# Base places of nodes without incoming edges: one row of each dense edge table, or 512 equal rows

## The chip, the cores and the metric

The kernel runs on one core of a Trainium2 chip. The metric is the device time of one execution in microseconds (us), as the median of several runs. The core has five engines with a queue of instructions each: PE (TensorE, matrix products), DVE (VectorE), ACT (ScalarE), POOL (GpSimd) and SP (SyncE, which here only issues DMAs), and 16 DMA engines that all queues share.

## The reference

A graph network over 100,000 nodes of 128 float32 features and 50,000 edges, sorted by target. Four layers follow each other, each as `x = layernorm(x + layer(x))`:

```python
# L0: two SAGE convolutions
h = relu(mean(x[src] -> dst) @ W_l1 + x @ W_r1 + b1)
y = mean(h[src] -> dst) @ W_l2 + h @ W_r2 + b2
# L1: h = relu(x @ W1 + b1);  y = relu(relu(h @ W_self + mean(h[src] -> dst) @ W_neigh + b) @ W2 + b2)
# L2: max over relu(x @ W_pool + b)[src] -> dst, norm, relu; then a mean over h[src] -> dst
# L3: attention over the edges with a softmax per target, then a feed-forward part
```

`mean(v[src] -> dst)` is a segment mean: each target node gets the mean of its edges' source rows. A node that is no edge's target has an empty segment: its mean, or maximum, is 0.

## The kernel before, in words

Nodes and edges are worked in units of 512 rows (UNIT), as 128 partitions with G = 4 rows each: 196 units of nodes and 98 units of edges, so EP = 98 x 512 = 50,176 edge places. Segment sums are scans along the sorted edges; the last edge of a target holds the finished value.

The intermediate results of the edges stand in dense tables R2, R3, R4 and R5 in HBM, one row for each edge place. A layer needs, for each edge, the aggregate of its source node. That is a row of R at the place of the source's last incoming edge. For a source without incoming edges it is a base row behind the edges' rows, at index EP, which holds what an empty segment gives (a bias, or zeros). Where each source's row stands is found once. Table T1 has 132 columns for each node, 128 for the aggregate and 4 for the place. At the start all of T1 is filled from the tile `fill1` with zeros and with EP as place (L352, by ACT's DMAs at L294 and L464). The first phase, `hop_first_phase`, scatters the aggregate and the place of each target's last edge over that (L679). `edges_l0_phase` gathers T1 at each edge's source (L646), and copies the place column to `src_place` (L946). From then on, `gather_index` (L692) takes the gather indices `idx_g` from `src_place`.

The phases in order, each a block in which all five queues run their own loops, and each ended by a meeting of the engines:

- `hop_first_phase`: gathers x, scatters T1; SP and ACT also fill T45 and T23. SP first stores the base rows of the four tables (L761).
- `edges_l0_phase`: gathers T1 at the sources. No scatter.
- `hop_l0_phase`: gathers R2 through `src_place` (L670), scatters T23 (L679), and does the nodes' work for layer 0.
- `edges_l1_phase`: gathers R3 through `src_place` (L646), no scatter. PE, ACT and DVE work off each edge unit in a pipeline of 20 steps; SP stores `xb_e`, `xb_t` (from `edges_xt`) and R4 (from `edges_rows`).
- `hop_l2_phase`: gathers R4, scatters T45, and does the nodes' work for layer 1.
- `layer_2_phase`: gathers R5 (L1652) and does the nodes' work for layer 2.
- `attention_phase` and `final_phase`: gather xa through `target_idx`, not through `src_place`; no R table.

Each gather of a unit is four indirect DMAs of POOL, each of 128 rows of 512 B (528 B from T1), so 392 for each phase. The order of the work is written out in the loops; a semaphore for each buffer slot says when it may be used again. In `edges_l0_phase` eight slots of rows can be in flight, in the later ones four.

Of the kernel before, what the change touches and what calls it, by code (L numbers as in the profile page):

```python
# [6 lines left out]
I32 = mybir.dt.int32  # L7
# [5 lines left out]
P = 128  # L13
D = 128
# [108 lines left out]
def build(nc, x_in, src_in, dst_in, type_in, w, out):  # L123
    ctx = ExitStack()
    with ctx:
# [3 lines left out]
        def sem(name):  # L129
            return ctx.enter_context(nc.semaphore(name))  # L130
# [26 lines left out]
        def dram(name, shape, dt=F32):  # L157
            return nc.dram_tensor(name, shape, dt, kind="Internal").ap()
# [5 lines left out]
        T1 = dram("T1", [NP, T1W])  # L164
        T23 = dram("T23", [NP, 2 * D])
        T45 = dram("T45", [NP, 2 * D])
        R2, R3, R4, R5 = (dram(f"R{k}", [EP + P, D]) for k in (2, 3, 4, 5))
        src_t = dram("src_t", [E_UNITS, P, UNIT])
        acc_e = dram("acc_e", [EP, D])
        xa_e = dram("xa_e", [EP, D])  # L170
# [80 lines left out]

        early = ExitStack()
        row_place = early.enter_context(nc.sbuf_tensor("row_place", [P, ROWS], F32))
        fill1 = early.enter_context(nc.sbuf_tensor("fill1", [P, G, T1W], F32))
        fill23 = early.enter_context(nc.sbuf_tensor("fill23", [P, G * 2 * D], F32))
        fill45 = early.enter_context(nc.sbuf_tensor("fill45", [P, G * 2 * D], F32))
# [6 lines left out]
        with ExitStack() as sub:  # L263
# [18 lines left out]
                sem("o_pad"), sem("o_copied"), sem("o_loaded"), sem("o_dve"), sem("o_sum"), sem("o_flag"))  # L282


            o_at, o_zeros = sem("o_at"), sem("o_zeros")
            o_keys, o_keys_used, o_step, o_ranked, o_column, o_put = (
                sem("o_keys"), sem("o_keys_used"), sem("o_step"), sem("o_ranked"), sem("o_column"), sem("o_put"))
            with nc.Block() as block:
                @block.scalar
                def _(act):  # L290

                    act.wait_ge(o_zeros, 1)
                    with act.Fori(0, N_UNITS // 2) as i:
                        act.dma_start(unit_rows(T1, i * UNIT), fill1[:, :, :].rearrange("p j f -> p (j f)")).then_inc(s_zero, 16)  # L294
# [23 lines left out]

                @block.gpsimd
                def _(pool):  # L320
                    nc.gpsimd.memset(pad_zero[:, :], 0).then_inc(o_pad, 1)
                    nc.gpsimd.memset(pad_big[:, :], BIG).then_inc(o_pad, 1)
                    nc.gpsimd.memset(stop[:, :], -1).then_inc(o_pad, 1)
                    nc.gpsimd.memset(e_dst[:, PER:PER + 1], BIG).then_inc(o_pad, 1)
                    pool.wait_ge(o_copied, 16 * 8)
                    pool.wait_ge(o_flag, 1)
                    flag = pool.value_load(unordered[0:1, 0:1])
                    with pool.If(flag > 0):
                        nc.gpsimd.iota(e_ati[:, :], pattern=[[1, PER]], base=0, channel_multiplier=PER).then_inc(o_keys_used, 1)
                        nc.gpsimd.iota(keys_i[:, :], pattern=[[1, KEYS]], base=0, channel_multiplier=0).then_inc(o_keys_used, 1)  # L330
                        with pool.Fori(0, E // KEYS) as c:
                            pool.wait_ge(o_keys_used, pool.to_reg(c + 3))
                            nc.gpsimd.dma_start(keys_i[:, :], dst_in[bass.ds(c * KEYS, KEYS)].partition_broadcast(LINES)).then_inc(o_keys, 16)
                        pool.wait_ge(o_ranked, 1)
                        with pool.Fori(0, PER) as r:
                            staged, put = pool.to_reg(r * 5 + 5), pool.to_reg(r * 48 + 48)
                            for k, table in enumerate((rank_i, rank_next, e_src, e_dst, e_type)):
                                nc.gpsimd.tensor_copy(column[:, k:k + 1], table[:, bass.ds(r, 1)]).then_inc(o_column, 1)
                            pool.wait_ge(o_ranked, 1)
                            pool.wait_ge(o_column, staged)  # L340
                            for index, k, table in ((0, 2, ord_src), (1, 3, ord_dst), (0, 4, ord_type)):
                                nc.gpsimd.indirect_dma_start(
                                    table.rearrange("(a b) -> a b", b=1), bass.IndirectOffsetOnAxis(ap=column[:, index:index + 1], axis=0),
                                    column[:, k:k + 1], None).then_inc(o_put, 16)
                            pool.wait_ge(o_put, put)
                            nc.gpsimd.tensor_tensor(below_n[:, :], ones_col[:, :], ones_col[:, :], ALU.add)

                @block.vector
                def _(dve):
                    nc.vector.memset(zeros[:, :], 0.0)  # L350
                    nc.vector.memset(fill1[:, :, 0:D], 0.0)
                    nc.vector.memset(fill1[:, :, D:T1W], float(EP)).then_inc(o_zeros, 1)  # L352
                    nc.vector.memset(ones_col[:, :], 1.0).then_inc(o_dve, 1)
                    dve.wait_ge(o_pad, 4)
                    dve.wait_ge(o_loaded, 16 * 4)
                    nc.vector.tensor_tensor(drops[:, :], e_dst[:, 0:PER], e_dst[:, 1:PER + 1], ALU.is_gt).then_inc(o_dve, 1)
                    dve.wait_ge(o_dve, 2)
                    nc.vector.tensor_reduce(out=drop[:, :], in_=drops[:, :], axis=AX.X, op=ALU.add).then_inc(o_dve, 1)
                    dve.wait_ge(o_sum, 1)
                    nc.vector.tensor_copy(unordered[:, :], ps[0][0:1, 0:1]).then_inc(o_flag, 1)  # L360
                    dve.wait_ge(o_flag, 1)
                    flag = dve.value_load(unordered[0:1, 0:1])
                    with dve.If(flag > 0):

                        dve.wait_ge(o_keys_used, 2)
                        nc.vector.memset(e_rank[:, :], 0.0)
                        nc.vector.tensor_copy(e_at[:, :], e_ati[:, :])
                        nc.vector.tensor_copy(key_at, keys_i[:, :]).then_inc(o_at, 1)
                        nc.vector.tensor_scalar(e_key[:, :], e_dst[:, 0:PER], -2.0, None, ALU.mult).then_inc(o_keys_used, 1)
                        dve.wait_ge(o_keys_used, 3)  # L370
                        with dve.Fori(0, E // KEYS) as c:
                            loaded, places, doubled = dve.to_reg(c * 16 + 16), dve.to_reg(c + 1), dve.to_reg(c + 4)
                            dve.wait_ge(o_keys, loaded)
                            nc.vector.tensor_scalar(keys, keys_i[:, :], 2.0, None, ALU.mult).then_inc(o_keys_used, 1)
                            with dve.Fori(0, PER) as r:
                                at = c * (4 * PER) + r * 4
                                in_line, compared, counted = (dve.to_reg(at + k) for k in (1, 2, 3))
                                dve.wait_ge(o_keys_used, doubled)
                                dve.wait_ge(o_at, places)
                                nc.vector.scalar_tensor_tensor(out=below, in0=key_at, scalar=e_at[:, bass.ds(r, 1)], in1=keys,  # L380
                                                               op0=ALU.is_lt, op1=ALU.subtract).then_inc(o_step, 1)
                                dve.wait_ge(o_step, in_line)
                                nc.vector.tensor_scalar(below, below, e_key[:, bass.ds(r, 1)], None, ALU.is_gt).then_inc(o_step, 1)
                                dve.wait_ge(o_step, compared)
                                nc.vector.tensor_reduce(out=below_n[:, :], in_=below, axis=AX.X, op=ALU.add).then_inc(o_step, 1)
                                dve.wait_ge(o_step, counted)
                                nc.vector.tensor_tensor(e_rank[:, bass.ds(r, 1)], e_rank[:, bass.ds(r, 1)], below_n[:, :], ALU.add).then_inc(o_step, 1)
                            nc.vector.tensor_scalar(key_at, key_at, float(KEYS), None, ALU.add).then_inc(o_at, 1)
                        dve.wait_ge(o_step, 4 * PER * (E // KEYS))
                        nc.vector.tensor_copy(rank_i[:, :], e_rank[:, :])  # L390
                        nc.vector.tensor_scalar(rank_next[:, :], e_rank[:, :], 1.0, None, ALU.add).then_inc(o_ranked, 1)
# [351 lines left out]
        def hop_first_phase(x_table, to_table):  # L743

            q = take(E_UNITS, ["idx", "tr", "cp", "scan", "post", "sidx", "rows"], [], [("keep", 16), ("saved", 16)], [("gath", 64), ("scat", 64)])
            with ExitStack() as sub:
# [11 lines left out]
                @block.sync  # L758
                def _(sp):
                    for table, fill in ((R2, wide["L0_b2"]), (R3, zeros), (R4, wide["L2_b1"]), (R5, wide["L2_b2"])):  # L760
                        sp.dma_start(table[EP:EP + P, :], fill[:, 0:D]).then_inc(s_zero, 16)  # L761

                    def body(t):
                        for s in range(ES):
# [9 lines left out]
                                sp.dma_start(unit_rows(T45, t.i * (NS * UNIT) + (2 * s + k) * UNIT), fill45[:, :]).then_inc(s_zero, 16)  # L774

                    turns(sp, ES, E_UNITS, body, lag=4)
                    sp.wait_ge(s_zero, 16 * (3 * N_UNITS + 4))
                    for s in range(ES):
                        sp.wait_ge(q["saved"][s], q["saved"].base[s] + 16 * in_slot(E_UNITS, ES, s))

# [1538 lines left out]
```

## Time and profile before

| | |
|---|---|
| median of 3 runs | 8271.21 us (8259.81 to 8277.99) |
| the profiled execution | 8237.31 us |
| its span, first to last instruction | 8235.7 us |
| mean granted TensorE clock | 0.877 |
| busy: PE, DVE, ACT, POOL | 5767.6, 5127.7, 4322.5, 5637.1 us |
| mean DMA rate over the span | 233 GB/s |
| q1, q0, q10 (share of 16 engines) | 52.2%, 17.3%, 5.2% |

No engine is busy throughout: each phase has another limit, so each is read by itself. q0 is the queue of the DMAs that POOL issues, q1 and q10 those that SP and ACT issue. A queue's share is the time that its packets took, over 16 engines and the window. "Idle before" in a row of POOL is the time between indirect DMAs, and "issue" in it is time with no wait that the profile shows.

### The profile page before, as it was taken

How to read it: one execution, taken by the hardware profiler on the slowest of the kernel's cores; microseconds unless marked ns; L12 is line 12 of the kernel's file. 1: busy time of each engine (PE TensorE's matmuls, PEld its weight loads, DVE VectorE, ACT ScalarE, POOL GpSimd, SP SyncE). 2: the span in 40 equal slices, each digit the busy share in tenths (PEclk: the TensorE clock that was granted, in tenths of full speed). 3: DMA queues.
4: the chain of work that ended last, by engine and by line, in shares of the span. 5: the costliest groups of instructions: out<-in, count | busy, mean ns of one | idle time of the engine just before them, and what ended most of it. 6: DMA issues, size and time to landing. Idle time of an engine off the chain costs nothing. (4 is left out here: it accounts for less than half of the span.)

```text
span 8235.7 us, 145584 instructions
## 1 busy us (share of the span) xinstructions
PE 5767.6 (70%) x31574; PEld 4064.6 (49%) x31574; DVE 5127.7 (62%) x14004; ACT 4322.5 (52%) x10294; POOL 5637.1 (68%) x4923
## 2 busy tenths in 40 slices
PE   0222227777777667777777777888877777799998
PEld 0222225656566545555565555666643333355554
DVE  1222214544444445577787785777777777799999
ACT  0000002234444445568888896888853233377777
POOL 0777777767777776646665664444447777799999
PEclk7555558999999889889999998999989998899999
DMA  9888876779999999988888898999942223244443
GB/s 316 303 286 289 291 256 188 216 234 328 323 329 336 295 199 243 237 251 261 265 266 266 275 280 253 306 307 309 306 144 86 92 94 96 95 147 147 147 147 122
DMA packets 1310955, 1921.00 MB, mean 233 GB/s; under 512 B 169869, under 2 KB 632177, under 8 KB 1310672
## 3 DMA queue, kind: packets, MB, share of 16 engines
q1 hardware_dynamic: 1098502, 1471.88, 52.2%
q0 software_dynamic: 150528, 289.36, 17.3%
q10 hardware_dynamic: 61690, 157.43, 5.2%
q14 instruction: 185, 1.52, 0.1%
q8 instruction: 50, 0.82, 0.0%
HBM read 1036.71 MB, written 929.20 MB: 239 GB/s over the span
## 5 line engine op out<-in xcount | busy, mean ns | idle before, releaser
L670 POOL DMA_INDIRECT hop_raw<-R,idx_g x784 | 847.8, 1081 | 473.6 <-issue 394.1
L679 POOL DMA_INDIRECT T<-hop_rows,idx_s x784 | 848.8, 1083 | 421.2 <-issue 217.7
L1652 POOL DMA_INDIRECT layer_raw<-R,idx_g x392 | 435.6, 1111 | 571.7 <-issue 561.9
L789 PE MATMUL ps<-ident,first_raw 128*128 128x128 f32 x392 | 109.0, 433 | 812.9 <-DMA first_raw<-in_x_dram,idx_g 812.9
L646 POOL DMA_INDIRECT edges_raw<-R,idx_g x392 | 429.6, 1096 | 218.1 <-issue 184.5
L670 POOL DMA_INDIRECT first_raw<-in_x_dram,idx_g x392 | 417.7, 1066 | 225.7 <-issue 123.6
L810 ACT COPY first_xt<-ps 128x512 f32<-128x512 f32 x98 | 57.4, 586 | 974.3 <-PE ps L789 974.3
L2136 POOL TENSOR_TENSOR inv_root<-f_var,minus_half 128x12 f32<-128x12 f32 x204 | 478.5, 2346 | 56.4 <-DVE f_var L2277 56.4
L1881 POOL DMA_INDIRECT s_h<-xa,idx_t x392 | 393.2, 1003 | 178.3 <-issue 127.0
L1890 POOL DMA_INDIRECT T<-att_rows,idx_s x392 | 432.1, 1102 | 119.5 <-issue 117.9
L837 DVE COPY first_rows<-row_place 128x16 f32 (+1 forms) x98 | 17.8, 182 | 791.4 <-PE ps L796 791.4
L789 PEld LDWEIGHTS ps<-ident,first_raw 128*128 128x128 f32 x392 | 70.1, 217 | 841.7 <-issue 567.1
L646 POOL DMA_INDIRECT edges_raw<-T,idx_g x392 | 396.0, 1010 | 128.5 <-issue 112.9
L679 POOL DMA_INDIRECT T<-first_rows,idx_s x392 | 392.6, 1002 | 119.5 <-issue 118.0
L621 PE MATMUL ps<-sb_L_W,hop_mhid 128*128 128x128 f32 x1568 | 238.0, 299 | 278.6 <-DVE hop_nz L1548 275.9
L1130 DVE TENSOR_TENSOR hop_acc<-hop_acc,hop_raw 128x512 f32<-128x512 f32 x98 | 68.0, 693 | 553.8 <-DMA hop_raw<-R,idx_g 552.2
L2087 ACT ACTIVATE s_c<-ps,shift,inv_root 128x128 f32<-128x128 f32 x784 | 295.2, 457 | 216.7 <-DVE shift L2231 216.5
L1968 ACT COPY s_b<-ps 128x512 f32<-128x512 f32 x98 | 57.4, 586 | 652.8 <-PE ps L1924 652.8
L621 PEld LDWEIGHTS ps<-sb_L_W,hop_mhid 128*128 128x128 f32 x1568 | 207.0, 206 | 303.7 <-issue 159.0
L1695 PE MATMUL ps<-ones,layer_nsq 128*128 128x1 f32 x1568 | 206.7, 253 | 180.5 <-ACT layer_nsq L1742 180.5
L2141 POOL TENSOR_TENSOR s_c<-s_c,wide_L_g 128x512 f32<-128x512 f32 x196 | 327.8, 1672 | 2.0 <-ACT s_c L2087 2.0
L731 ACT ACTIVATE hop_ny<-hop_nacc,hop_nsh,hop_nrs 128x128 f32<-128x128 f32 x784 | 325.3, 499 | 0.0
(301 smaller groups left out, 20287.6 us busy)
## 6 DMA issues: line engine op xcount, KB each, us to landing
T<-fill SPq DMA_DIRECT2D x196, 512.0 KB
T<-fill ACTq DMA_DIRECT2D x196, 512.0 KB
hop_na<-T SPq DMA_DIRECT2D x392, 256.0 KB
layer_nag<-T SPq DMA_DIRECT2D x196, 512.0 KB
T<-fill ACTq DMA_DIRECT2D x196, 264.0 KB
hop_nag<-T SPq DMA_DIRECT2D x196, 264.0 KB
f_ag<-T SPq DMA_DIRECT2D x196, 264.0 KB
R<-edges_rows SPq DMA_DIRECT2D x196, 256.0 KB, 14.1
```

The lines of the kernel that those rows point to most:

```text
L621: last = nc.tensor.matmul(bank[:, j * P:(j + 1) * P], lhs[:, j * P:(j + 1) * P], weights[:, :], start=True, stop=True)
L646: nc.gpsimd.indirect_dma_start(raw[:, s % slots, j, :], None, from_table[:, :], bass.IndirectOffsetOnAxis(ap=idx_g[:, s % 4, j:j + 1], axi ...
L670: nc.gpsimd.indirect_dma_start(raw[:, s, j, :], None, from_table[:, :], bass.IndirectOffsetOnAxis(ap=idx_g[:, s, j:j + 1], axis=0)).then_i ...
L679: nc.gpsimd.indirect_dma_start(to_table[:, :], bass.IndirectOffsetOnAxis(ap=idx_s[:, u % 4, j:j + 1], axis=0), rows_out[:, u % 4, j, :], None,
L731: last = nc.scalar.activation(rows(y)[:, j, :], rows(z)[:, j, :], ACT.Identity, bias=shift[:, j:j + 1], scale=scale[:, j:j + 1])
L1652: nc.gpsimd.indirect_dma_start(raw[:, s, j, :], None, R5[:, :], bass.IndirectOffsetOnAxis(ap=idx_g[:, s, j:j + 1], axis=0)).then_inc(q["ga ...
L1695: last = nc.tensor.matmul(ps[4 + n % 2][:, j:j + 1], n_sq[:, n % 2, j * P:(j + 1) * P], ones1[:, :], start=True, stop=True)
L1881: nc.gpsimd.indirect_dma_start(rows(xd[:, s, :])[:, j, :], None, table[:, :], bass.IndirectOffsetOnAxis(ap=idx_t[:, s, j:j + 1], axis=0)). ...
L1890: nc.gpsimd.indirect_dma_start(agg[:, :], bass.IndirectOffsetOnAxis(ap=idx_s[:, u % 4, j:j + 1], axis=0), rows_out[:, u % 4, j, :], None, ...
L2087: last = nc.scalar.activation(y4[:, j, :], z4[:, j, :], ACT.Identity, bias=shift[:, at, k, j:j + 1], scale=inv_root[:, at, k, j:j + 1])
L2136: nc.gpsimd.tensor_tensor(inv_root[:, (s - 1) % 4, :, :].rearrange("p a b -> p (a b)"), f_var[:, (s - 1) % 4, :], minus_half[:, :], ALU.po ...
L2141: nc.gpsimd.tensor_tensor(rows(w2[:, u % 4, :]), rows(w2[:, u % 4, :]), each_row("L3_g2"), ALU.mult).then_inc(q["w2"][u], 1)
```

## The change

The tables R2 to R5 get 512 equal base rows (UNIT) behind the edges' rows, where 128 were laid out and one was used. SP stores them in four DMAs for each table in place of one. And the place in T1 of a node without incoming edges is no longer EP for all: row j of partition p of each unit gets EP + 4p + j, which POOL writes once as an iota and DVE copies to `fill1`. So nodes n and n + 512 share a base row, and neighbours don't.

```diff
-        R2, R3, R4, R5 = (dram(f"R{k}", [EP + P, D]) for k in (2, 3, 4, 5))
+        R2, R3, R4, R5 = (dram(f"R{k}", [EP + UNIT, D]) for k in (2, 3, 4, 5))
...
+        bare_place = early.enter_context(nc.sbuf_tensor("bare_place", [P, G], I32))
...
                 @block.gpsimd
                 def _(pool):
+                    nc.gpsimd.iota(bare_place[:, :], pattern=[[1, G]], base=EP, channel_multiplier=G).then_inc(o_bare, 1)
                     nc.gpsimd.memset(pad_zero[:, :], 0).then_inc(o_pad, 1)
...
                     nc.vector.memset(fill1[:, :, 0:D], 0.0)
-                    nc.vector.memset(fill1[:, :, D:T1W], float(EP)).then_inc(o_zeros, 1)
+                    dve.wait_ge(o_bare, 1)
+                    nc.vector.tensor_copy(fill1[:, :, D:T1W], bare_place[:, :].unsqueeze(2).to_broadcast([P, G, T1W - D])).then_inc(o_zeros, 1)
...
                     for table, fill in ((R2, wide["L0_b2"]), (R3, zeros), (R4, wide["L2_b1"]), (R5, wide["L2_b2"])):
-                        sp.dma_start(table[EP:EP + P, :], fill[:, 0:D]).then_inc(s_zero, 16)
+                        for k in range(G):
+                            sp.dma_start(table[EP + k * P:EP + (k + 1) * P, :], fill[:, 0:D]).then_inc(s_zero, 16)
...
-                    sp.wait_ge(s_zero, 16 * (3 * N_UNITS + 4))
+                    sp.wait_ge(s_zero, 16 * (3 * N_UNITS + 4 * G))
```

## Rows read from the trace of the kernel before

**Rows 1.** The windows view: window, length, busy us (count) by engine, PEclk, DMA share, GB/s.
```profile
1249.00:1765.00 516.00, 395.69 (x2485) 312.30 (x2485) 248.17 (x753) 122.38 (x192) 394.26 (x391) 0.93 0.68 208
1765.00:2880.00 1115.00, 854.72 (x4965) 651.07 (x4963) 483.00 (x1109) 520.23 (x1083) 835.36 (x784) 0.91 1.01 318
2880.00:3520.00 640.00, 459.27 (x2465) 333.25 (x2466) 347.71 (x798) 308.70 (x699) 429.56 (x392) 0.88 0.98 227
...
3579.00:5005.00 1426.00, 1093.67 (x6664) 823.99 (x6664) 1107.66 (x3624) 1237.32 (x3234) 861.29 (x784) 0.94 0.88 265
5005.00:6010.00 1005.00, 808.96 (x5374) 648.11 (x5374) 721.58 (x2751) 835.25 (x2260) 435.62 (x392) 0.95 0.96 302
```

**Rows 2.** DMA view of 1249:1765, then 2880:3520, 2890:2990, 5005:6010; queue: packets, MB, share.
```profile
DMA packets 67401, 107.26 MB, mean 208 GB/s; under 512 B 12359, under 2 KB 24903, under 8 KB 67390
...
q0 software_dynamic: 12543, 26.52, 22.6%
...
DMA packets 87210, 145.04 MB, mean 227 GB/s; under 512 B 14519, under 2 KB 25440, under 8 KB 87196
...
q0 software_dynamic: 12445, 25.53, 44.2%
...
DMA packets 9729, 16.80 MB, mean 168 GB/s; under 512 B 1982, under 2 KB 2974, under 8 KB 9723
...
q0 software_dynamic: 2339, 4.81, 55.9%
...
DMA packets 136748, 303.23 MB, mean 302 GB/s; under 512 B 20026, under 2 KB 20026, under 8 KB 136731
...
q0 software_dynamic: 12454, 25.54, 17.9%
```

**Rows 3.** Waits of 3000:3520, then 5005:6010: us in total, times, longest us.
```profile
ACT edges_xt L1271 <- DMA xb_t<-edges_xt: 231.5, 65, 8.3
DVE edges_rows L1327 <- DMA R<-edges_rows: 210.5, 61, 9.3
...
DVE layer_ninv L1784 <- ACT layer_nsd L1761: 248.4, 97, 6.8
...
ACT layer_nrel L1740 <- PE ps L607: 149.8, 100, 5.2
```

**Rows 4.** POOL by lines in 1249:1765, 2880:3520, 2890:2990, 1765:2880 (two rows), 3579:5005 (two).
```profile
L646 POOL DMA_INDIRECT edges_raw<-T,idx_g x391 | 395.0, 1010 | 119.3 <-issue 112.9 <-DVE src_place L946 6.4
...
L646 POOL DMA_INDIRECT edges_raw<-R,idx_g x392 | 429.6, 1096 | 218.1 <-issue 184.5 <-DVE idx_g L692 24.0 <-PE ps L607 9.5
...
L646 POOL DMA_INDIRECT edges_raw<-R,idx_g x78 | 77.1, 989 | 23.8 <-issue 22.3 <-PE ps L607 1.5
...
L670 POOL DMA_INDIRECT hop_raw<-R,idx_g x392 | 441.3, 1126 | 151.6 <-issue 134.7 <-DVE idx_g L692 16.9
L679 POOL DMA_INDIRECT T<-hop_rows,idx_s x392 | 394.0, 1005 | 121.8 <-issue 118.8 <-DVE hop_rows L1147 2.7 <-DMA T<-hop_rows,idx_s 0.3
...
L679 POOL DMA_INDIRECT T<-hop_rows,idx_s x392 | 454.8, 1160 | 299.4 <-DVE hop_rows L714 179.3 <-issue 98.8 <-DMA hop_rows<-R 15.2
L670 POOL DMA_INDIRECT hop_raw<-R,idx_g x392 | 406.5, 1037 | 321.9 <-issue 259.4 <-DVE idx_g L692 62.6
```

**Rows 5.** DVE by lines, 1765:2880: the addition that waits for the gather.
```profile
L1130 DVE TENSOR_TENSOR hop_acc<-hop_acc,hop_raw 128x512 f32<-128x512 f32 x98 | 68.0, 693 | 553.8 <-DMA hop_raw<-R,idx_g 552.2 <-DMA hop_acc<-acc_e 1.6
```

**Rows 6.** Timeline: start us, us, engine, line, operation [idle before <-releaser].
```profile
182.82 0.37 SPq L761 DMA_DIRECT2D R<-wide_L_b  x1
...
183.24 0.42 SPq L761 DMA_DIRECT2D R<-zeros  x1
183.71 0.90 SPq L761 DMA_DIRECT2D R<-wide_L_b  x2
...
184.65 0.43 SPq L772 DMA_DIRECT2D first_mask<-keep_row  x1
...
196.19 1.22 DVE L829 TENSOR_TENSOR_SCAN first_agg<-first_mask,first_xt 128x512 f32<-128x512 f32 x1 [13.03 <-ACT first_xt L810]
```

More of the change, by code:

```diff
@@ L282, in build @@
                 sem("o_pad"), sem("o_copied"), sem("o_loaded"), sem("o_dve"), sem("o_sum"), sem("o_flag"))
-            o_at, o_zeros = sem("o_at"), sem("o_zeros")
+            o_at, o_zeros, o_bare = sem("o_at"), sem("o_zeros"), sem("o_bare")
             o_keys, o_keys_used, o_step, o_ranked, o_column, o_put = (
```

## The prediction

> **What bounds the kernel now.** I began with the windows view, cut at the phases' borders [rows 1]: 1249 to 1765 us is `edges_l0`, 1765 to 2880 `hop_l0`, 2880 to 3520 the gathers of `edges_l1`, 3579 to 5005 `hop_l2`, 5005 to 6010 `layer_2`. The two edge phases issue the same 392 gathers of 128 rows each, and no scatters. The first needs 516 us, the second 640 us. The first reads T1, at rows that are spread as the sources are. The second reads R3, at the places that `src_place` holds, and that is what the change touches.
>
> How many places are equal can be counted in the reference's data: 65,141 of the 100,000 nodes are no edge's target, and 32,493 of the 50,000 edges have such a node as source. Today all of these read row EP of R2 to R5. A gather of 128 rows thus reads one row some 83 times.
>
> Next the DMA view [rows 2], for queue q0 (the one that GpSimd's gathers use). Its share times 16 engines times the window, over the gathers, is the engine time of one gather: in `edges_l0` 0.226 x 16 x 516 / 391 = 4.8 us; in `edges_l1` 0.442 x 16 x 640 / 392 = 11.5 us; in `layer_2` 0.179 x 16 x 1005 / 392 = 7.3 us. A row of T1 even has 16 B more than one of R3. Load alone does not tell them apart: between 2890 and 2990 us, before this phase's stores run, the core moves 168 GB/s, less than the 208 of `edges_l0`, and a gather takes 0.559 x 16 x 100 / 78 = 11.5 us of engine time [rows 2, 4]. The repeated row is what is left.
>
> Then, who pays. The DMA share of `edges_l1` is 0.98, so 627 us of each engine's time in 640 us, while PE is busy 459, DVE 348, ScalarE 309 and GpSimd 430 us [rows 1]. The waits [rows 3] name the landing of stores as the main stall: ScalarE's `edges_xt` waits 231.5 us for `xb_t`, DVE's `edges_rows` 210.5 us for the store of its rows to R4. The DMA engines bound this phase, and 283 us of their 627 are the gathers.
>
> The other three phases that read through `src_place`: in `hop_l0` GpSimd is idle before its indirect DMAs almost only for "issue", some 0.3 us for each (134.7 and 118.8 us of 151.6 and 121.8) [rows 4]; it is the bound. `layer_2` waits between ScalarE, PE and DVE (149.8 and 248.4 us) [rows 3], with ScalarE busy 835 of 1005 us [rows 1]; its share of 0.96 is high, but no wait for a DMA is among the long ones. In `hop_l2` ScalarE is busy 1237 of 1426 us [rows 1]. GpSimd there waits for others (`hop_rows` 179.3 us), and for a DMA only 15.2 us [rows 4].
>
> **The change, part by part.** First the gain in `edges_l1`. The 512 copies of the base row stand in 256 KB, and each is read by some 63 edges in a phase, where one row was read by 32,493. I take the price of `edges_l0`, 4.8 us of engine time a gather, since it is the row with the same instruction count, a similar rate and spread places. The DMA work falls by (11.5 - 4.8) x 392 / 16 = 164 us to 463 us, below GpSimd's own time. Then GpSimd is next: 429.6 us busy, and the idle time it has when nothing holds it, 119.3 us as in `edges_l0`. Now its idle time is 218.1 us [rows 4], so at most 99 us go. Not all: a gather instruction takes 1096 ns over the phase but 989 ns in 2890 to 2990, when the packets are as long, but DVE has less to do [rows 4]. So its length goes with the other engines' work, not with the row. Its lengthening, (1096 - 989) x 392 = 42 us, grows where GpSimd idles less, by 640/545: 7 us back. Of the 24.0 us for `idx_g` I leave 9 for the phase's start. 99 - 7 - 9 gives **83 us**. The bounds: with `layer_2`'s 7.3 us a gather the DMA work falls by only 103 us to 524, 96% of GpSimd's 545, and half of the stalls stay: 45 us. At the most it is the 99.
>
> `hop_l0`: its gathers land sooner, and DVE's `hop_acc`, which waits 552.2 us for them [rows 5], starts sooner; but GpSimd gives the rate, 0. If DVE's work then falls elsewhere, the gather can go from 1126 to `edges_l0`'s 1010 ns, -45 us, or the scatter from 1005 to the 1160 ns of `hop_l2`, +61 us [rows 4]. I take 0, since the same DVE work meets the same count of indirect DMAs. `hop_l2` and `layer_2`: 0, hidden behind ScalarE, PE and DVE; if that cover is gone it is the 15.2 us of `hop_l2`, and nothing above.
>
> What is added: SP issues 16 stores for the base rows in place of 4. Those 4 take 0.37 + 0.42 + 0.90 = 1.7 us, so 12 more are 5.1 us, ahead of the first mask's load at 184.65 us [rows 6]. Behind them on SP's queue are the masks and T45's fills, and the scan waits for the mask. The first scan starts at 196.19 and today waits for the gathered rows, 11 us after the mask's issue, so most of the delay is hidden; later masks stand behind two big fills each, so I cost it at 2 us, bounds 0 and 5.1. GpSimd's iota and DVE's small copy, with its wait for the iota, in place of a memset: one small instruction each at the very start of 8235 us, for which I take 0 (bounds 0 and 1 us). Nothing else is added: the gathers, scatters and their bytes are the same.
>
> The sum: -83 + 2 = **-81 us**. The profiled execution took 8237.31 us (its span is 8235.7), so the changed kernel would take 8156 us in such an execution. The median of the runs is 8271.21, so I predict 8190 us there, 0.98% less. The profiled execution was 0.4% below the median; what this difference is, is not in the trace, and I carry it over.
>
> **A rule against it.** "HBM Reference" of the Trainium skill, section Latency, gives an access 0.2 us on average and 2 us under high load: what makes a packet long would be load, and not which row it reads. By this the row's spread is worth nothing, and the time would be 8273 us. Here the trace disagrees: 11.5 us a gather at 168 GB/s against 4.8 at 208 and 7.3 at 302 [rows 2].
>
> **Rivals.** *A: the rows were not the cause* (or the change doesn't spread the reads as it says). Packets of R3 stay at 11.5 us of engine time, DMA share stays 0.98, only the 2 us of SP come: 8273 us. For it: the four R tables stand at other addresses, and the same count of equal reads costs 7.3 us in one phase and 11.5 in the other, so something beside the row has a say. Against it: the quiet stretch above. 9%.
>
> *B: more phases gain.* `edges_l1` gives its 99 us, `hop_l0`'s gathers fall to 1010 ns (45 us), and `hop_l2` gets its 15 us: -159 + 2, so 8114 us. For it: the DMA share is 1.01, 0.88 and 0.96 in these phases [rows 1], so each latency there falls. Against it: no long wait on those engines is for a gather but that of `hop_acc`, which is not the bound. 14%.
>
> *C: slower.* In `hop_l0` the landing of a gather is what starts DVE's block. Today that block falls on GpSimd's gathers (1126 ns) and leaves its scatters alone (1005 ns) [rows 4]. Landing earlier, the block moves under the scatters; in `hop_l2`, where DVE works through them, they take 1160. If the gathers stay at 1126 ns, this costs 392 x 0.155 = 61 us. It turns the sum when `edges_l1` gives less than about 40 us, which is near the low bound: -39 + 61 + 5 is +27, 8298 us. For it: `hop_l0` is bound by GpSimd, so each ns counts. Against it: a block that leaves the gathers shortens them. 5%. "GPSIMD Engine Reference" of the Trainium skill, section Specifications, says that GpSimd's SBUF access is shared with VectorE, and that DVE instructions with two SBUF inputs contend. By that rule the place of DVE's work decides the length of an indirect DMA; the trace agrees in that the same gather takes 989 ns in one stretch and 1096 over the phase [rows 4].
>
> **How the numbers follow.** The forecast, -81 us with -40 to -99 as its own range, has 72%. A change of 0.2% (16.5 us) is about what a measurement of this kernel can tell from none. Faster than that are the forecast and B: 86%. A is the middle: 9%. Slower is C: 5%. The forecast's own range is 8172 to 8231; two in ten may be left out, so the range takes in most of B below and comes near A above, whose spread of runs (8259.81 to 8277.99) it just touches: 8118 to 8262 us.
>
> **What would show it.** In the changed profile q0's share in `edges_l1` should fall from 44.2% to 22% or 25% of a shorter phase, its DMA share to about 0.85; the waits for `xb_t` and for `edges_rows`'s stores should shrink to a small part; GpSimd's idle time there should be nearly all "issue" at 0.3 us each, and the 392 gathers end some 83 us sooner after the phase's start. `hop_l0`, `hop_l2`, `layer_2`, attention and the last phase should have their length within 15 us. The forecast is wrong if q0's share stays (A), if the stalls of `edges_l1` go but another wait replaces them, such as PE, DVE and ScalarE among themselves, or if the POOL rows of `hop_l0` differ by more than 40 ns (B or C).

## The result, and the profile after

| | before | changed |
|---|---|---|
| median of the runs | 8272.73 us (8259.81 to 8277.99, 4 runs) | 8088.05 us (8076.98 to 8092.71, 4 runs) |
| ratio | | 0.978, 95% interval 0.9768 to 0.9791 |
| the profiled execution | 8237.31 us | 8087.15 us |

The change gains 185 us. I had forecast 81, with 8118 us as the low end of the range; the time lies 30 us below it. The direction was right, and so was the main place, `edges_l1`. The size was not, and three more phases gained.

The page of the changed kernel, its span, the busy times and q0's row (before: 17.3%):

```profile
span 8085.5 us, 145599 instructions
...
PE 5730.4 (71%) x31574; PEld 4031.4 (50%) x31574; DVE 5132.6 (63%) x14004; ACT 4325.1 (53%) x10294; POOL 5651.2 (70%) x4924
...
q0 software_dynamic: 150528, 289.36, 12.2%
```

The windows view of the changed kernel, with the same columns as [rows 1], for `edges_l0`, `hop_l0`, the gathers of `edges_l1`, `hop_l2` and `layer_2`:

```profile
1246.00:1793.00 547.00, 400.88 (x2548) 317.63 (x2548) 257.78 (x783) 124.83 (x196) 410.82 (x393) 0.94 0.67 201
1793.00:2876.00 1083.00, 846.58 (x4900) 645.74 (x4900) 473.70 (x1079) 517.28 (x1079) 832.12 (x784) 0.90 0.98 325
2876.00:3410.00 534.00, 432.83 (x2502) 308.89 (x2503) 361.16 (x808) 317.74 (x711) 415.41 (x390) 0.95 0.83 276
3465.00:4874.00 1409.00, 1098.75 (x6664) 825.01 (x6664) 1105.69 (x3627) 1237.19 (x3234) 865.96 (x784) 0.93 0.84 268
4874.00:5902.00 1028.00, 821.53 (x5488) 658.08 (x5488) 745.20 (x2844) 868.54 (x2352) 447.81 (x393) 0.95 0.87 300
```

The window that holds the gathers of `edges_l1` is now 534 us long where it was 640, while DVE, ACT and POOL have about the same work. DMA share is 0.83, and it was 0.98. The DMA view of 2876:3410, 2890:2990 and 4874:5902, which answers [rows 2] (four rows, the middle two for 2890:2990):

```profile
q0 software_dynamic: 12431, 25.49, 18.8%
...
DMA packets 12518, 21.22 MB, mean 212 GB/s; under 512 B 2332, under 2 KB 3767, under 8 KB 12511
...
q0 software_dynamic: 2427, 4.98, 19.2%
...
q0 software_dynamic: 12544, 25.72, 7.6%
```

By the prediction's own formula a gather's engine time is 0.188 x 16 x 534 / 390 = 4.1 us in `edges_l1` (11.5 before) and 0.076 x 16 x 1028 / 392 = 3.2 us in `layer_2` (7.3 before). That is below the 4.8 us of `edges_l0` that I had taken. The waits of the changed kernel in 3000:3410 (us in total, times, longest us), against [rows 3]:

```profile
PEld ps L610 <- DMA edges_raw<-R,idx_g: 120.4, 69, 3.6
ACT edges_hid L1259 <- PE ps L624: 105.1, 73, 4.3
POOL edges_raw L649 <- issue: 79.2, 260, 0.3
```

The waits for the two stores, 231.5 and 210.5 us before, over the whole phase (2876:3465):

```profile
DVE edges_rows L1331 <- DMA R<-edges_rows: 4.7, 5, 1.5
...
ACT edges_xt L1275 <- DMA xb_t<-edges_xt: 0.9, 2, 0.8
```

PE now waits for the gathered rows themselves, and POOL only for "issue", 0.3 us each. POOL by lines in 1246:1777, 2876:3410 and 1793:2876, against [rows 4]:

```profile
L649 POOL DMA_INDIRECT edges_raw<-T,idx_g x392 | 410.5, 1047 | 128.5 <-issue 115.0 <-DVE idx_g L695 9.5 <-DVE src_place L950 3.7
...
L649 POOL DMA_INDIRECT edges_raw<-R,idx_g x390 | 416.2, 1067 | 127.8 <-issue 105.8 <-DVE idx_g L695 16.5 <-PE ps L610 5.5
...
L682 POOL DMA_INDIRECT T<-hop_rows,idx_s x392 | 420.3, 1072 | 122.0 <-issue 119.0 <-DVE hop_rows L1151 3.0
L673 POOL DMA_INDIRECT hop_raw<-R,idx_g x392 | 412.2, 1051 | 136.7 <-issue 119.1 <-DVE idx_g L695 17.3 <-DVE hop_acc L1134 0.3
```

In `edges_l1` POOL's idle time fell from 218.1 to 127.8 us, what `edges_l0` has (128.5). It is the bound there now.

**Phase lengths.** I took the time of each phase's first gather from the timelines of POOL, so that a phase's end is part of it. Attention ends here with its last scatter. In us; the last column is what the changed kernel gains on a second profile of before:

| phase | before | before, second profile | changed | gain |
|---|---|---|---|---|
| up to `edges_l0` | 1247 | 1242 | 1246 | -4 |
| `edges_l0` | 531.9 | 538.4 | 546.7 | -8 |
| `hop_l0` | 1101.4 | 1092.9 | 1083.4 | 10 |
| `edges_l1` | 698.7 | 713.0 | 588.7 | 124 |
| `hop_l2` | 1431.9 | 1442.8 | 1409.5 | 33 |
| `layer_2` | 1040.4 | 1041.6 | 1027.6 | 14 |
| attention | 1080.6 | 1084.0 | 1079.7 | 4 |
| the last | 1103.9 | 1105.5 | 1104.0 | 2 |

`edges_l0` reads no R table; its length is between 531.9 and 546.7 us in all the profiles of this study, with either kind of base row, so its 8 us are what one profile differs from another. In `edges_l1` the last gather is issued 637.5 us after the first in before, 655.4 in the second profile and 536.3 in the changed kernel: 101 and 119 us sooner, where I had said 83.

### The profile page after: what moved, and what is told of

Its sections match the earlier page's. It is cut to its first block and busy times, and to the rows that moved or that the text cites. A ratio compares the mean times of both kernels' runs of the same rounds, so it can differ in the third digit from the quotient of the medians.

```text
span 8085.5 us, 145599 instructions
## 1 busy us (share of the span) xinstructions
PE 5730.4 (71%) x31574; PEld 4031.4 (50%) x31574; DVE 5132.6 (63%) x14004; ACT 4325.1 (53%) x10294; POOL 5651.2 (70%) x4924
## 5 line engine op out<-in xcount | busy, mean ns | idle before, releaser
L682 POOL DMA_INDIRECT T<-hop_rows,idx_s x784 | 882.8, 1126 | 420.6 <-issue 214.7
L673 POOL DMA_INDIRECT hop_raw<-R,idx_g x784 | 816.0, 1041 | 423.1 <-issue 353.9
L649 POOL DMA_INDIRECT edges_raw<-R,idx_g x392 | 418.1, 1067 | 128.4 <-issue 106.4
L649 POOL DMA_INDIRECT edges_raw<-T,idx_g x392 | 410.5, 1047 | 128.5 <-issue 115.0
```

Of the source, the lines that this page charges most:

```text
L649: nc.gpsimd.indirect_dma_start(raw[:, s % slots, j, :], None, from_table[:, :], bass.IndirectOffsetOnAxis(ap=idx_g[:, s % 4, j:j + 1], axi ...
L673: nc.gpsimd.indirect_dma_start(raw[:, s, j, :], None, from_table[:, :], bass.IndirectOffsetOnAxis(ap=idx_g[:, s, j:j + 1], axis=0)).then_i ...
L682: nc.gpsimd.indirect_dma_start(to_table[:, :], bass.IndirectOffsetOnAxis(ap=idx_s[:, u % 4, j:j + 1], axis=0), rows_out[:, u % 4, j, :], None,
```

## The experiments

**A second profile of before.** The kernel unchanged.

> The kernel before once more, for a second profiled execution of it. Theory 1 (the changed kernel's gain beyond the 150 us that the two profiled executions differ by is the profiled execution of before, which was a short one, at 8237 against a median of 8271): this profile's span comes out at 8255 to 8280 us, and the extra 20 to 40 us lie in phases that read R2 to R5. Rival (the rest of the gain lies outside these phases, or in what a profile hides): the span is 8237 again, within 5 us, and the median 8271.

Measured: 8274.93 us against 8271.49, ratio 1.0004 (0.9994 to 1.0013), profiled span 8260.6 us. So the profiled execution that I had worked from was a short one. Of the 25 us that the second took more, 14 lie in `edges_l1` and 11 in `hop_l2` (table above); `hop_l0` is 8.5 shorter and `edges_l0` 6.5 longer. Its windows row and POOL's row for the gathers of `edges_l1`:

```profile
2874.00:3530.00 656.00, 466.24 (x2466) 340.44 (x2467) 347.09 (x799) 309.00 (x701) 429.45 (x392) 0.87 0.99 221
...
L646 POOL DMA_INDIRECT edges_raw<-R,idx_g x392 | 429.8, 1096 | 235.8 <-issue 198.1 <-PE ps L607 20.2 <-DVE idx_g L692 17.5
```

POOL idles 235.8 us here, where [rows 4] have 218.1. Theory 1 held in the main: the four phases that read R2 to R5 are 18 us longer together.

**One phase, and all but that one.** `gather_index` gets a flag; where it is set, the index is the smaller of the place and EP, so the single base row:

```diff
-                nc.vector.tensor_copy(idx_g[:, u % 4, :], index[:, bass.ds(t.row(u, G), G)]).then_inc(q["idx"][u], 1)
+                if one:
+                    nc.vector.tensor_scalar(idx_g[:, u % 4, :], index[:, bass.ds(t.row(u, G), G)], float(EP), None, ALU.min).then_inc(q["idx"][u], 1)
+                else:
+                    nc.vector.tensor_copy(idx_g[:, u % 4, :], index[:, bass.ds(t.row(u, G), G)]).then_inc(q["idx"][u], 1)
```

Only `edges_l1` with 512 rows:

> The changed kernel, but only edges_l1 uses the 512 base rows; hop_l0, hop_l2 and layer_2 take the minimum of the place and EP as index, so the single row, by a DVE instruction in place of the copy. Theory 1 (edges_l1 gives most, the other three phases the rest through DMA work that their long pipelines feel): ratio to before 0.985 to 0.988, so -100 to -120 us, and edges_l1 lasts 589 us from its first gather to that of hop_l2, the other phases are as before (1101, 1432, 1040). Rival (the phases depend on each other, or the whole gain needs all four): under -80 us or over -150.

Only the other three phases with 512 rows:

> The reverse: hop_l0, hop_l2 and layer_2 use the 512 rows, edges_l1 the single one. Theory 1: edges_l1 lasts 690 to 700 us as before; the other three are shorter by 18, 22 and 13 us as in the changed kernel's profile, 53 us in all, and up to 85 by the medians: ratio 0.990 to 0.994. The prediction's own terms for these phases (0 each): ratio 0.999 to 1.001. The two experiments' gains should add to the whole, 184 us.

| | ratio to before | median | `hop_l0` | `edges_l1` | `hop_l2` | `layer_2` |
|---|---|---|---|---|---|---|
| only `edges_l1` | 0.9829 (0.9815 to 0.9842) | 8125.54 | 1098.8 | 576.0 | 1434.4 | 1039.5 |
| all but `edges_l1` | 0.9936 (0.9922 to 0.9949) | 8217.82 | 1084.2 | 716.9 | 1410.8 | 1027.4 |

Against the 8271.49 us of before, `edges_l1` alone gives 146 us, and the other three 54. Together that is 200, a little over the 185 of the whole, so they are additive within some 15 us. Each phase changes only where its own reads are spread. The gain of `edges_l1` is larger than I expected even after the result (100 to 120), and with the single row the phase took 716.9 us where I had said 690 to 700. POOL by lines over its gathers, and the DMA row, in the kernel that spreads only this phase:

```profile
L649 POOL DMA_INDIRECT edges_raw<-R,idx_g x392 | 408.1, 1041 | 128.4 <-issue 107.9 <-DVE idx_g L698 13.2 <-PE ps L610 7.3
...
q0 software_dynamic: 12471, 25.57, 18.8%
```

**Only the starts of the three phases.** The flag, but the first units of `hop_l0`, `hop_l2` and `layer_2` keep the 512 rows. The expectation says 12 units. Since each turn also writes the index of the unit that follows it, the edit gives the 512 rows to 13 (52 gathers):

```diff
+                if starts[0] and isinstance(t.i, int) and t.i < 3:
+                    one = False
```

> 512 base rows for the first 12 units (48 gathers) of hop_l0, hop_l2 and layer_2 only; all their other units, and edges_l1, take the minimum with EP and so the single row. Theory (in these three phases the gain is made at their start, where up to 16 gathers stand ahead of the first loads on the DMA engines; in the steady state other engines give the rate): hop_l0, hop_l2 and layer_2 are shorter by 14, 10 and 12 us, ratio 0.9950 to 0.9965; the 54 us of all their units are more only by hop_l2's 12 us or so after its start. Rival (the whole phase gives the gain, a little for each unit): ratio 0.999 to 1.000.

The reason for this one is in the timelines. POOL at the start of `layer_2` in before, gathers 16 and 17 (start us, us, [idle before]), and DVE's copy of the index that gather 17 uses:

```profile
5029.90 0.95 POOL L1652 DMA_INDIRECT layer_raw<-R,idx_g  x1 [0.30 <-issue]
...
5048.07 0.15 DVE L692 COPY idx_g<-src_place 128x4 int32<-128x4 int32 x1
5048.98 0.95 POOL L1652 DMA_INDIRECT layer_raw<-R,idx_g  x1 [18.13 <-issue]
```

and the same in the changed kernel, where the phase starts at 4874.2:

```profile
4893.40 0.94 POOL L1656 DMA_INDIRECT layer_raw<-R,idx_g  x1 [0.30 <-issue]
...
4901.03 0.15 DVE L695 COPY idx_g<-src_place 128x4 int32<-128x4 int32 x1
4901.95 0.94 POOL L1656 DMA_INDIRECT layer_raw<-R,idx_g  x1 [7.61 <-issue]
```

The 17th gather has 18.1 us of idle time before it in before and 7.6 after. The profile calls this "issue", but both times the gather starts 0.9 us after DVE's copy of its index. DVE makes this copy in its own order of work, behind the nodes' work of the turn. So POOL waits for DVE, and DVE for the chain that begins with the first loads. The DMA view of the first 50 us (5011:5061 and 4874:4924) shows what these loads share. Before:

```profile
q1 hardware_dynamic: 4900, 11.81, 65.9%
q0 software_dynamic: 640, 1.31, 23.4%
```

After:

```profile
q1 hardware_dynamic: 5902, 13.92, 77.3%
q0 software_dynamic: 768, 1.57, 9.5%
```

POOL issues 16 gathers within 20 us, while the first loads of the nodes' units come in. With the single row they took 23.4% of the engines for 1.31 MB, with 512 rows 9.5% for 1.57 MB, and q1 moved 13.92 MB in the same time in place of 11.81. The granted TensorE clock of these 50 us was 0.75 before and 0.91 after, with PE busy 34.4 and 38.5 us; what part of the start's gain comes through the clock no run separates.

Measured: 8236.99 us, ratio 0.9965 (0.9952 to 0.9979), so some 29 us of the 54. `hop_l0` 1085.5 us and `hop_l2` 1421.9 are shorter by 7 to 16 and 10 to 21 us (against the two profiles of before), `layer_2` 1033.7 by 7 or 8 only. The theory holds for `hop_l0`: its 49th gather comes 94 us after the phase's start in place of 108 or 109, and its last at 1033 us, where all units spread have 1031 (and the two profiles of before 1048 and 1035, so part of the start's gain can be lost again later). It holds for a part of `hop_l2`: the 49th gather comes at 110 us, as with all units spread (109) and not as before (119), but the last one at 1333 us, where all units spread have 1323 and before 1344 and 1355. For `layer_2` the other profiles settle most of the 6 us that seem missing. Its start is the same in both kernels, and yet gather 17 came at 33 us here and at 27 with all units spread. With 4 or 2 neighbouring rows in all units (below) it came at 32 and 34 us, and the phase took 1032.3 and 1035.1 us. So 1033.7 us is within what the phase takes with spread rows, 1026.5 to 1035.1.

**How many rows, and how far apart.** Each of these is the changed kernel with another iota for the base places. The first uses 4 neighbours (EP to EP+3):

```diff
-                    nc.gpsimd.iota(bare_place[:, :], pattern=[[1, G]], base=EP, channel_multiplier=G).then_inc(o_bare, 1)
+                    nc.gpsimd.iota(bare_place[:, :], pattern=[[1, G]], base=EP, channel_multiplier=0).then_inc(o_bare, 1)
```

> The changed kernel with 4 base rows in use instead of 512, next to each other (iota by j alone: EP to EP+3, 2 KB in all), each read by a quarter of the 32,493 edges. Theory 1a (reads of one 512 B row queue behind each other; any division of them by 4 takes most of the queue away): ratio 0.978 to 0.982, edges_l1 600 us or less. Theory 1b (what queues is a larger piece of memory than a row, which 4 neighbours share): ratio 0.995 to 1.000, edges_l1 690 to 717 us.

The second steps by 128 rows, `pattern=[[P, G]]`:

> The same 4 base rows, but 64 KB apart (EP, EP+128, EP+256, EP+384). Theory 1a: the same as with 4 neighbours, 0.978 to 0.982. Theory 1b: better than the 4 neighbours, 0.978 to 0.985, if 64 KB is far enough. If both are near 1.000, the count of distinct rows decides and 4 are too few.

The third is constant, `pattern=[[0, G]]`:

> The changed kernel with its 16 stores, its iota and its copy, but the iota is constant (EP), so all base reads go to one row again. Both theories: as before, ratio 0.999 to 1.001 (the prediction's 2 us for SP's stores are within that). Rival (the gain comes from the added stores, the tables' new sizes and so their places in memory, and not from the spread): 0.978 to 0.990.

4 KB apart, `pattern=[[8, G]]`:

> 4 base rows 4 KB apart (EP, +8, +16, +24). Four rows 512 B apart gave the whole gain (0.978) and four 64 KB apart nothing (0.999): so the count of rows is not what matters, but which part of memory serves them. Theory 2 (memory is divided among parts by low address bits, in pieces of a few KB at most, and the same part comes again within 64 KB): 4 KB apart still are different parts, ratio 0.978 to 0.985, edges_l1 near 585 us. Rival 2 (the parts change with each 512 B or 1 KB and come again within 4 KB): ratio 0.995 to 1.000, edges_l1 near 715 us.

8 KB apart, `pattern=[[16, G]]`, run last of all:

> 4 base rows 8 KB apart (EP, +16, +32, +48). 4 KB apart gave the whole gain, 16 KB apart none. If the part of memory is chosen by one bit above 4 KB and below 16 KB too, two of the four rows differ from the other two, and since two neighbours gave the whole gain this gives it too: ratio 0.978 to 0.982, edges_l1 near 585 us. If the bits that choose lie below 8 KB only: 0.998 to 1.002, edges_l1 near 715 us. A ratio between would mean that the parts are not equal.

16 KB apart, `pattern=[[32, G]]`:

> 4 base rows 16 KB apart (EP, +32, +64, +96). Theory 2 has no sure number: near 0.978 if the same part comes again only after more than 48 KB, near 0.999 if after 16 KB, and between (0.985 to 0.992) if two of the four rows share a part. Rival 2: 0.995 to 1.000, as with 4 KB.

Two neighbours, `pattern=[[1, 2], [0, 2]]`:

> Two base rows in use, EP and EP+1, each read by half of the 32,493 edges. If one part of memory serves 512 B or less, the halved queue gives a good part of the gain: edges_l1 600 to 640 us, ratio 0.980 to 0.988. If a part serves pieces of 1 KB or more, both rows share one as long as EP is even: ratio 0.998 to 1.001, edges_l1 near 715 us; then the 4 neighbours had two parts between them.

| base rows in use | ratio to before | `edges_l1` us |
|---|---|---|
| 1 (with all else of the change) | 1.0001 (0.9991 to 1.0012) | 725.9 |
| 2, 512 B apart | 0.9785 (0.9758 to 0.9812) | 581.2 |
| 4, 512 B apart | 0.9781 (0.9766 to 0.9796) | 584.1 |
| 4, 4 KB apart | 0.9786 (0.9760 to 0.9811) | 585.6 |
| 4, 8 KB apart | 1.0013 (1.0003 to 1.0023) | 738.4 |
| 4, 16 KB apart | 1.0019 (1.0007 to 1.0032) | 730.3 |
| 4, 64 KB apart | 0.9991 (0.9981 to 1.0001) | 715.6 |
| 512, side by side | 0.978 (0.9768 to 0.9791) | 588.7 |

q0's row of the DMA view over the gathers of `edges_l1`, first with two neighbours (2862:3391), then with four (2881:3413):

```profile
q0 software_dynamic: 12391, 25.41, 19.8%
...
q0 software_dynamic: 12475, 25.58, 18.7%
```

with 4 rows 4 KB apart (2867:3402):

```profile
q0 software_dynamic: 12481, 25.59, 20.1%
```

with 4 rows 8 KB apart (2873:3552):

```profile
q0 software_dynamic: 12413, 25.45, 45.0%
```

16 KB apart (2890:3562):

```profile
q0 software_dynamic: 12443, 25.53, 44.3%
```

64 KB apart (2875:3528), and POOL's row there:

```profile
q0 software_dynamic: 12375, 25.40, 39.6%
...
L649 POOL DMA_INDIRECT edges_raw<-R,idx_g x392 | 427.0, 1089 | 234.8 <-issue 187.3 <-DVE idx_g L695 28.5 <-PE ps L610 19.0
```

and with one row (2879:3543):

```profile
q0 software_dynamic: 12380, 25.40, 45.1%
```

This was the surprise. My theory 1a (the count of rows decides) falls with the 4 rows that gave nothing, and so does 1b as I had put it (a larger piece of memory, which neighbours share): neighbours are best. All eight lines of the table fit one rule: rows share the load where their distance is not a multiple of 8 KB, and don't where it is. Two rows 512 B apart give the whole gain, and four that are 8 KB or more apart give none, though each of them is read by a quarter of the edges. Rival 2 fell too, since 4 KB apart still is different. The single row also settles that the stores, the larger tables and the iota do nothing that this can tell: 1.0001, with an interval of 9 us to either side.

"The whole gain" is that of the runs' medians, whose intervals are 12 to 22 us to either side, and of `edges_l1`. In `hop_l2` the profiles differ: 1409.5 and 1410.8 us in the two kernels with 512 rows in all its units, and 1423.3, 1422.3 and 1417.0 with 4, 4 and 2 rows. Whether 512 rows are worth some 10 us more there, these few profiles don't decide.

**More slots in place of the spread.** The kernel before with 8 slots for the gathered rows of `edges_l1`:

```diff
-                raw, ht, xr, hid_t, z, y, xT, msg, agg, out_rows = (several("raw", 4, (G, D)), several("ht", 4), several("xr", 4), several("hid", 2),
+                raw, ht, xr, hid_t, z, y, xT, msg, agg, out_rows = (several("raw", 8, (G, D)), several("ht", 4), several("xr", 4), several("hid", 2),
...
-                                add_transposed(ps[u % 2], raw[:, u % 4, :, :], True).then_inc(q["lin"][u], 1)
+                                add_transposed(ps[u % 2], raw[:, u % 8, :, :], True).then_inc(q["lin"][u], 1)
```

> The kernel before, but edges_l1 has 8 slots for gathered rows instead of 4. Theory (the DMA engines' time is what runs out in edges_l1 while the single row makes packets long): no change, ratio 0.999 to 1.001, edges_l1 699 to 726 us. Rival (the gather's late landing holds POOL through the 4 slots, so more slots hide it as well as the spread does): edges_l1 falls by 30 us or more, ratio under 0.996.

Measured: 8280.64 us, ratio 1.0007 (0.9995 to 1.0019), `edges_l1` 717.8 us. Its windows row and q0's, over the gathers of `edges_l1`:

```profile
2890.00:3551.00 661.00, 465.31 (x2468) 338.47 (x2469) 347.84 (x801) 308.90 (x702) 429.28 (x392) 0.87 0.99 220
...
q0 software_dynamic: 12501, 25.64, 46.1%
```

The time and the share stay, which fits the theory, but it is no test of the rival. More slots can only help if POOL waits for them, and the profiles show what it does wait for. DVE and POOL in before (timelines in 3200:3260), one of the longer gaps:

```profile
3230.25 0.16 DVE L692 COPY idx_g<-src_place 128x4 int32 x1
...
3231.17 1.91 POOL L646 DMA_INDIRECT edges_raw<-R,idx_g  x1 [3.19 <-issue]
```

Here too a gather behind a gap starts 0.9 us after DVE's copy of its index, as in every gap of 1 us or more between 3220 and 3260 us, and so it is in the kernel with 8 slots (copy at 3230.95, gather at 3231.87). DVE writes one unit's index in each of its turns, behind its own work, and the index tile still has 4 slots. POOL's idle time stayed at 236.7 us, with only PE's part of it smaller (3.4 us, 20.2 in the second profile of before). So the gathers could not run further ahead, and whether they would gain if they could is open.

## Why the prediction was wrong

**What bounds `edges_l1`: right.** The DMA engines did (share 0.98), through long gather packets of equal rows. With the spread the share of q0 fell from 44.2% to 18.8%, where I had said 22 to 25%, and POOL became the bound, as forecast.

**The rule on HBM's latency under load: rightly set aside.** By "HBM Reference" of the Trainium skill, section Latency, load makes an access slow. Between 2890 and 2990 us the changed kernel moves 212 GB/s, more than the 168 before, with q0 at 19.2% in place of 55.9%. A gather's engine time fell from 11.5 to 0.192 x 16 x 100 / 77 = 4.0 us, though the core moved more. So the load of the whole memory did not make these packets long.

**The term of `edges_l1`, 83 us: mis-sized.** The two profiles of before and the changed kernel's differ by 110 and 124 us, the phase alone gave 146 us in the runs' median. Three steps of the term failed. (1) I took the cap of POOL's idle time from one execution, 218.1 us, and the phase has 235.8 in the second and 234.8 to 256.5 in the experiments in which it read the single row or its like, against 127.8 after. (2) I took 7 us off, since I expected the gather instruction to grow longer; it grew shorter, from 1096 to 1067 ns, 11 us. (3) I left out the phase's end, the time from the last gather to the next phase's first, which was 60 and 57 us in the two profiles of before and is 51 in the changed kernel's. The idle time itself was right for the execution that I worked from: 99 less the 9 us for the phase's start is 90, and it fell from 218.1 to 127.8, by 90. With it, 90 + 11 + 9 = 110 us; the second profile of before has 18 us more of idle time. (The 545 us for POOL's own time in that term should be 429.6 + 119.3 = 549, which moves nothing by more than 1 us.)

**The zeros of `hop_l0`, `hop_l2` and `layer_2`: wrong, 54 us in all.** I read the phases' rates off their long waits, and the rates are indeed held by other engines. But each of the three also has a start, in which the first loads come in beside the gathers that POOL issues at once. What I had wrong is the overlap: I let the other engines hide the gathers over the whole phase, and at its start they don't. The waits of before in 5005:6010 had a sign of it, in a row that I did not use:

```profile
PE ps L627 <- DMA layer_nx<-xb: 32.1, 4, 24.5
```

Four waits of 32.1 us in all, one of them 24.5, are a start, not a rate. In the changed kernel one wait of 23.4 us is left of them. The experiment on the starts gives 29 of the 54 us to the first units. For the rest, mostly in `hop_l2`'s steady part, where the DMA share is 0.84 and was 0.88, I have no wait that shrinks by as much, and leave it open.

**Rival B** (more phases gain) came nearest, at 8114 us, but by luck of its sum: it had 99, 45 and 15 us for `edges_l1`, `hop_l0` and `hop_l2` and none for `layer_2`, and the profiles have 110 to 124, 10 to 18, 22 to 33 and 13 to 14. **Rival C**'s price did not come. `hop_l0`'s scatters went from 1005 ns in [rows 4] to 1072, but the gathers from 1126 to 1051, so 392 x (0.067 - 0.075) = -3 us. Nor is it shown that the change moved DVE's work. POOL's rows for `hop_l0` in the second profile of the unchanged kernel (1781:2874):

```profile
L679 POOL DMA_INDIRECT T<-hop_rows,idx_s x392 | 411.3, 1049 | 134.4 <-issue 124.5 <-DVE hop_rows L1147 10.0
L670 POOL DMA_INDIRECT hop_raw<-R,idx_g x392 | 402.0, 1026 | 156.9 <-issue 134.4 <-DVE idx_g L692 21.2 <-DVE hop_acc L1130 1.2
```

The single row alone thus gives both splits, and my sign for B or C, a difference of 40 ns in these rows, tells nothing. **Rival A** is out.

**SP's 12 more stores**, 2 us: nothing that the single-row experiment could tell from 0 (1.0001, 0.9991 to 1.0012).

**The profiled execution against the median.** I carried over the 34 us between them as a constant. But the second profile of before, 25 us longer, has its excess in phases that the change shortens (14 us in `edges_l1`, 11 in `hop_l2`), and the changed kernel's profiled execution is at its median (8087.15 and 8088.05). So these us were most likely part of the gain, nearly a fifth of it.

## What to carry to other kernels

Where many descriptors of a gather read one row, a second copy next to it can be worth nearly as much as 512. Copies 8, 16 or 64 KB apart were worth nothing here, so put them side by side. And a DMA load that hides in a phase's steady state need not be hidden at the phase's start: price each phase's first 50 us apart, and take more than one profile before using its idle time as a cap or a shift between two rows as a sign. Where idle time is called "issue" and is longer than the usual 0.3 us, look in the timeline for what ended just before it.

## What the runs showed of the hardware

Two copies of the row 512 B apart took 0.198, and four that are 4 KB apart 0.201, of the DMA engines' time for the gathers' queue in `edges_l1`. Four copies 8, 16 or 64 KB apart took 0.450, 0.443 and 0.396, about as one row does (0.451). That fits a memory whose parts are chosen by address bits below 8 KB: it matters where in 8 KB a row lies, and not in which 8 KB. This is a reading; 1, 2 and 32 KB were not run, the tables' own addresses are not in the trace, and whether such a part is a channel or a bank no run shows. "DMA: Bandwidth & Descriptors" of the Trainium skill, section Latency and other measured facts, has DMA copies slow at large power-of-two row pitches, gives 4 KiB of padding as the cure, and infers aliasing of HBM channels, which it calls not verified. These runs agree with the padding, since 4 KB apart gave the whole gain, at strides from 8 KB on that are far below the pitches it lists; the channels they don't show.

Two copies are enough for `edges_l1`. A gather of 128 rows of R3 took 11.5 us of engine time with one base row, 4.1 with 512 and 4.3 with two (0.198 x 16 x 529 / 389). Each of the two is still read by half of the 32,493 edges, so the cost is not in proportion to the reads of one row. It looks like a queue that is gone once its rate is halved, which no run shows directly.
